# Two places moved in a selective scan: when a tile's parameters are fetched, and when ScalarE starts its output buffer

## The chip, the cores and the metric

The kernel runs on one core of a Trainium2 chip. The metric is the device time of one execution in microseconds, the median of several runs. A core has five engines with a queue of instructions each: TensorE (PE, with its weight loads shown apart as PEld), VectorE (DVE), ScalarE (ACT), GpSimd (POOL) and SyncE (SP), which here issues every DMA. The engines work on SBUF and on the accumulator memory PSUM, and they wait for one another only by semaphores.

## The reference

The program is a chain of four hybrid layers over 4 images of 64 x 64 positions and 96 channels. The change touches only the selective scans of the first two layers. A scan takes an input u, a step size delta, and two rows B and C of 16 states per position, for four directions k through the image:

```python
delta = softplus(delta + delta_bias)
def step(h, inp):
    dA = exp(dt[..., None] * A)          # A = -exp(A_logs), 16 states
    h = dA * h + (dt * ut)[..., None] * Bt
    y = einsum('bkdn,bkn->bkd', h, Ct)   # sum over the 16 states
    return h, y
y = scan(step) + D * u                   # then the four directions are added up
```

The outputs of the four directions are put back into the order of the image and summed, so the term in u is (sum of D over k) x u, once.

## The kernel before

The function selective_scan is called twice, with the tag l0s for layer 0 and l1s for layer 1. Each call handles T tiles one after the other, 6 tiles in l0s and 12 in l1s. A **tile** is 128 rows of channels over all positions. It has S **steps**: 16 in l0s (four directions, each in 4 chunks of 1024 positions) and 12 in l1s (four directions in 3 chunks of 704). A step has 16 **states**, and state i of a tile is state n = i % 16 of step s = i // 16. "State 21" below is thus state 5 of the second step.

For each state the engines do one piece of work each:

- ScalarE writes a = exp(dt x A) into one of two PSUM buffers (L720). It needs the scan two states back to be done with the buffer.
- TensorE spreads the row B over the partitions into the single PSUM buffer psB (L618), and VectorE multiplies it by du into b (L827). For the three states 5, 9 and 14 (ON_POOL) GpSimd makes that product instead (brow, L779).
- VectorE runs the recurrence (TENSOR_TENSOR_SCAN, L842).
- GpSimd multiplies the state by C into one of six buffers p (L789).
- TensorE adds p into the sum over states, psY (L628).
- SyncE fetches the C row four states ahead (L516), after GpSimd's product of this state.

TensorE's queue is in order: at each turn it does what belongs to state j (ahead_of, L631) and then adds state j - 7 (add_state, L621). At state 5 it also makes the step size of the *next* step into psB (step_size, L593, matmul at L603), from the weights wd. ScalarE turns that into softplus pieces at states 4 to 7 and GpSimd finishes them at states 6 to 9 (dt and du). GpSimd's product for state i needs the add of a state at least four before it on TensorE, since p has six buffers. VectorE adds psY into the output buffer yacc at state 5 of the next step (add_y, L845, TAKE = 5), the first time in a tile at state 21.

Two things happen once per tile:

- **Parameters.** SyncE loads parm and wd of the next tile (load_params, L496 to 498) at state 14 of the last step but one (FETCH_B, L549). TensorE waits for them at state 5 of the last step, ahead of the next tile's first step size, and VectorE waits for them at state 2 of the last step (params, L809, PARAMS = 2), where it makes A_next, dsum, scale and bias.
- **The output buffer.** The previous tile's yacc is stored to memory by SyncE in four pieces at states 6 to 9 of the first step (store_y, L507). ScalarE then writes yacc = u x dsum in four pieces, one after each of its exponentials of states 12 to 15 (BEGIN_Y, L723 to 734). The first piece waits for y_stored, y_added and u_loaded.

Tiles run in a hardware loop on TensorE, ScalarE, GpSimd and VectorE. SyncE's part is written out tile by tile. The order of every queue is written out by hand; the loops over states in the code below are unrolled.

Of the kernel before, what the change touches and what calls it, by code (L numbers as in the profile page):

```python
# [22 lines left out]
START = 20  # L23
# [7 lines left out]
class Names:  # L31
# [11 lines left out]
    def sem(self, name):  # L43
        self.sems.append(self.ctx.enter_context(self.nc.semaphore(f"{self.tag}_{name}")))
        return self.sems[-1]
# [289 lines left out]
def selective_scan(nc, tag, groups, height, width, halves, u_of, y_of, b_in, bc_in, r_in, par, wdt, sel_b,  # L335
# [4 lines left out]
    S = K * halves  # L340
# [15 lines left out]

    PROJECT, TO_X, ABS, EXP, RELU, ADD1, SUB1, LN = 5, 4, 5, 5, 7, 6, 6, 7
    REST, LOG, DT, DU = 6, 7, 8, 9
    PARAMS, TAKE, BEGIN_Y = 2, 5, 12
    PIECES = 4  # L360
    STORE_Y, FETCH_B, FETCH_R = 6, 14, 1
    per_tile = 32 * PIECES
    per_row = 16 * shared
    SPAN = 128 // shared
# [35 lines left out]
    with ExitStack() as ctx:  # L400
# [44 lines left out]
        dt_mm = sem("dt_mm")  # L445
# [30 lines left out]
        @block.sync  # L476
        def _(sp):
            sp.dma_start(selB[:], sel_b).then_inc(sel_loaded, 16)
            sp.dma_start(ident[:], ident_d).then_inc(sel_loaded, 16)

            def load_rt(g, s):

                k, c = s // halves, s % halves
                x = slice(c * C, (c + 1) * C)
                if r_rows:
                    sp.dma_start(rt[:, s % 2, :].rearrange("r (j p) -> r j p", j=r_rows),
                                 r_in[g, k].rearrange("r (j p) -> r j p", j=r_rows)[:, :, c * RP:(c + 1) * RP]).then_inc(rt_loaded[s % 2], 16)
                else:
                    sp.dma_start(rt[:, s % 2, :], r_in[g, k, :, x]).then_inc(rt_loaded[s % 2], 16)

            def load_Bt(g, s):

                k, c = s // halves, s % halves
                sp.dma_start(Bt[:, s % 2, :], b_in[g, k, :, c * C:(c + 1) * C]).then_inc(Bt_loaded[s % 2], 16)

            def load_params(j):  # L496
                sp.dma_start(parm[:], par[j]).then_inc(params_loaded, 16)
                sp.dma_start(wd[:], wdt[j]).then_inc(params_loaded, 16)

            def piece(m):  # L500
                return slice(m * L // PIECES, (m + 1) * L // PIECES)

            def load_u(g, j, m):
                for n, (s, z) in enumerate(((0, 64), (64, 128))):
                    sp.dma_start(u[s:z, piece(m)], u_of(g, j, n)[:, piece(m)]).then_inc(u_loaded, 16)

            def store_y(g, j, m):  # L507
                for n, (s, z) in ((1, (64, 128)), (0, (0, 64))):
                    sp.dma_start(y_of(g, j, n)[:, piece(m)], yacc[s:z, piece(m)]).then_inc(y_stored, 16)

            def load_c(g, i):

                k, c = i // N // halves, i // N % halves
                for q in range(shared):
                    o = (shared + q) * N + i % N
                    sp.dma_start(c_[q * SPAN:(q + 1) * SPAN, i % CB, :],  # L516
                                 bc_in[g, k, o:o + 1, c * C:(c + 1) * C].to_broadcast([SPAN, C])).then_inc(c_loaded[i % CB], 16)

            def load_brow(g, s, x):

                k, c = s // halves, s % halves
                for q in range(shared):
                    o = q * N + ON_POOL[x]
                    sp.dma_start(brow[q * SPAN:(q + 1) * SPAN, x, :],
                                 bc_in[g, k, o:o + 1, c * C:(c + 1) * C].to_broadcast([SPAN, C])).then_inc(brow_loaded[x], 16)

            def tile(g, j, nxt, before):

                t = g * 3 + j
                for i in range(I):  # L530
                    s, n = i // N, i % N
                    sp.wait_ge(p_made, START + t * I + i + 1)
                    if i + CB < I:
                        load_c(g, i + CB)
                    elif nxt:
                        load_c(nxt[0], i + CB - I)
                    if n in ON_POOL:
                        if s + 1 < S:
                            load_brow(g, s + 1, ON_POOL.index(n))
                        elif nxt:  # L540
                            load_brow(nxt[0], 0, ON_POOL.index(n))
                    if n == FETCH_R and (s + 2 < S or nxt):

                        sp.wait_ge(dt_mm, START + t * S + s + 1)
                        if s + 2 < S:
                            load_rt(g, s + 2)
                        else:
                            load_rt(nxt[0], s + 2 - S)
                    if n == FETCH_B and (s + 2 < S or nxt):  # L549

                        sp.wait_ge(b_spread, START + (t * S + s + 1) * ND)
                        if s + 2 == S:
                            load_params(nxt[1])
                        if s + 2 < S:
                            load_Bt(g, s + 2)
                        else:
                            load_Bt(nxt[0], s + 2 - S)
                    if before and s == 0 and STORE_Y <= n < STORE_Y + PIECES:

                        sp.wait_ge(y_added, START + t * S)  # L560
                        store_y(*before, n - STORE_Y)
                    if nxt and s == S - 1 and n % 2 == 0 and n < 2 * PIECES:

                        sp.wait_ge(du_made, START + t * S + S)
                        sp.wait_ge(y_started, START + PIECES * (t + 1))
                        load_u(*nxt, n // 2)

            load_params(0)
            load_rt(0, 0)
            load_Bt(0, 0)  # L570
            for m in range(PIECES):
                load_u(0, 0, m)
            for x in range(NP):
                load_brow(0, 0, x)
            for i in range(CB):
                load_c(0, i)
            load_rt(0, 1)
            load_Bt(0, 1)
            before = None
            for g in range(groups):  # L580
                for j in range(3):
                    tile(g, j, (g, j + 1) if j < 2 else (g + 1, 0) if g + 1 < groups else None, before)
                    before = (g, j)
            sp.wait_ge(y_added, START + T * S)
            for m in range(PIECES):
                store_y(*before, m)
            sp.wait_ge(y_stored, START + per_tile * T)
# [2036 lines left out]
def hybrid(nc, a, y):  # L2624

    def scratch(name, shape, dt=F32):
# [16 lines left out]
                a["L0xpar"].rearrange("k m t -> m k t"), a["identb"], b0, bc0, s0)  # L2643
    ranks_branch(nc, s0, a["identb"], r0)
    selective_scan(nc, "l0s", 2, 64, 64, 4,
                   lambda g, j, n: u0[g * 2 + n, j * 64:(j + 1) * 64, :], lambda g, j, n: y0[g * 2 + n, j * 64:(j + 1) * 64, :],
                   b0, bc0, r0,
# [7 lines left out]
    dft_rows(nc, x1, a["dftr"], f1)  # L2655
    gated_branch(nc, f1, a["dftc"], a["L1win"], a["L1cpar"], a["L1wx"], u1, z1, b1, bc1, r1)
    selective_scan(nc, "l1s", 4, HF, WF, 3,
                   lambda g, j, n: u1[g, j * 128 + n * 64:j * 128 + n * 64 + 64, :],
                   lambda g, j, n: y1[g, j * 128 + n * 64:j * 128 + n * 64 + 64, :],
# [167 lines left out]
```

## Time and profile before

| | us |
|---|---|
| median of 3 runs | 15669.01 |
| lowest and highest of them | 15659.47 and 15670.94 |
| the profiled execution, its own time | 15681.87 |
| its span in the trace | 15680.1 |
| VectorE busy | 12097.7 (77%) |
| GpSimd busy | 10832.2 (69%) |
| TensorE busy | 11127.6 (71%) |
| ScalarE busy | 6942.0 (44%) |

The two scans run from 1100 to 6370 us and from 7530 to 13190 us of the trace, two thirds of the span. Idle time is listed in the trace with the releaser, which is the instruction whose semaphore came last. Idle time of an engine that has slack costs nothing, so it has to be asked which engine has none. TensorE's clock has two levels; a granted clock of 1.00 stands for 2.4 GHz and 0.50 for 1.2 GHz.

### The profile page before, as it was taken

What the parts mean: (1) busy time and instruction counts of PE and PEld (TensorE: products, weight loads), DVE (VectorE), ACT (ScalarE), POOL (GpSimd) and SP (SyncE); (2) the same over time, 40 slices, a digit from 0 to 9 for tenths busy, and PEclk for the clock granted to TensorE, in tenths of its full rate; (3) what the DMA queues carried; (4) which work ended last, traced back from release to release, by engine and by line L of the source; (5) the groups of instructions that cost most, each with busy time, mean ns of one, the idle gap of its engine ahead of it and who ended that gap; (6) DMA issues with size and microseconds to landing.
All of it is one profiled execution on the core that took longest, in us unless ns stands there. A gap on an engine that the chain in (4) does not pass through costs nothing. (4 is left out here: it accounts for less than half of the span.)

```text
span 15680.1 us, 152765 instructions
## 1 busy us (share of the span) xinstructions
PE 11127.6 (71%) x35656; PEld 5583.8 (36%) x35656; DVE 12097.7 (77%) x11212; ACT 6942.0 (44%) x8851; POOL 10832.2 (69%) x5782
## 2 busy tenths in 40 slices
PE   6537777777777777766677777777777777668466
PEld 3322222222222222243333333333333334456255
DVE  2339999999999999644799999999999997242355
ACT  6544444444444444424444444444444444213144
POOL 0019999999999999200799999999999996004100
PEclk6769989998999999767899999999999999758765
DMA  3337777777777777432566666666666665343411
GB/s 102 99 99 190 191 192 190 193 189 194 192 193 190 194 189 192 140 101 73 150 185 185 185 185 185 184 183 184 185 184 186 184 185 164 85 136 93 101 52 45
DMA packets 1051902, 2482.60 MB, mean 158 GB/s; under 512 B 290401, under 2 KB 388969, under 8 KB 1033649
## 3 DMA queue, kind: packets, MB, share of 16 engines
q1 hardware_dynamic: 1051057, 2473.45, 59.1%
q8 instruction: 272, 4.46, 0.1%
q14 instruction: 573, 4.69, 0.1%
HBM read 2234.19 MB, written 238.73 MB: 158 GB/s over the span
## 5 line engine op out<-in xcount | busy, mean ns | idle before, releaser
L789 POOL TENSOR_TENSOR l1s_p<-l1s_h,l1s_c 128x704 f32<-128x704 f32 x2304 | 3834.4, 1699 | 189.2 <-PE l1s_psY L628 134.2
L789 POOL TENSOR_TENSOR l0s_p<-l0s_h,l0s_c 128x1024 f32<-128x1024 f32 x1536 | 3582.2, 2352 | 106.9 <-PE l0s_psY L628 76.2
L628 PE MATMUL l1s_psY<-l1s_p,l1s_ident 128*128 128x512 f32 (+1 forms) x9216 | 3437.5, 508 | 106.3 <-DVE l1s_yacc L853 92.2
L628 PE MATMUL l0s_psY<-l0s_p,l0s_ident 128*128 128x512 f32 x6144 | 3209.6, 657 | 118.4 <-DVE l0s_yacc L853 109.0
L720 ACT ACTIVATE l1s_a<-l1s_dt,l1s_A 128x704 f32<-128x704 f32 x2304 | 1954.2, 848 | 2514.2 <-DVE l1s_h L842 2507.0
L720 ACT ACTIVATE l0s_a<-l0s_dt,l0s_A 128x1024 f32<-128x1024 f32 x1536 | 1712.9, 1115 | 2525.5 <-DVE l0s_h L842 2508.7
L628 PEld LDWEIGHTS l1s_psY<-l1s_p,l1s_ident 128*128 128x128 f32 x9216 | 1735.2, 207 | 1686.7 <-issue 1376.3
L842 DVE TENSOR_TENSOR_SCAN l0s_h<-l0s_a,l0s_h,l0s_b 128x1024 f32<-128x1024 f32 x936 | 2173.9, 2343 | 0.0
L842 DVE TENSOR_TENSOR_SCAN l1s_h<-l1s_a,l1s_h,l1s_b 128x704 f32<-128x704 f32 x1248 | 2064.7, 1674 | 0.0
L628 PEld LDWEIGHTS l0s_psY<-l0s_p,l0s_ident 128*128 128x128 f32 x6144 | 1266.4, 210 | 1549.4 <-issue 1260.4
L827 DVE TENSOR_TENSOR l1s_b<-l1s_du,l1s_psB 128x704 f32<-128x704 f32 x1872 | 1627.3, 869 | 201.0 <-PE l1s_psB L618 144.0
L618 PE MATMUL l1s_psB<-l1s_Bt,l1s_selB 96*128 96x512 bf16 (+1 forms) x3744 | 915.3, 327 | 1177.0 <-DVE l1s_b L827 1145.6
L827 DVE TENSOR_TENSOR l0s_b<-l0s_du,l0s_psB 128x1024 f32<-128x1024 f32 x1248 | 1500.5, 1202 | 137.3 <-PE l0s_psB L618 103.9
L618 PE MATMUL l0s_psB<-l0s_Bt,l0s_selB 96*128 96x512 bf16 x2496 | 801.2, 404 | 1074.2 <-DVE l0s_b L827 1061.5
L842 DVE TENSOR_TENSOR_SCAN l1s_h<-l1s_a,l1s_b 128x704 f32<-128x704 f32 x624 | 995.2, 1613 | 93.3 <-ACT l1s_a L720 54.1
L2200 POOL TENSOR_TENSOR l2c_t<-l2c_t 128x384 f32<-128x384 f32 x128 | 127.5, 996 | 1201.8 <-DVE l2c_t L2191 1201.8
L618 PEld LDWEIGHTS l0s_psB<-l0s_Bt,l0s_selB 96*128 96x128 bf16 x2496 | 192.6, 101 | 2020.2 <-DVE l0s_b L827 1700.3
L618 PEld LDWEIGHTS l1s_psB<-l1s_Bt,l1s_selB 96*128 96x128 bf16 x3744 | 275.4, 100 | 1583.4 <-DVE l1s_b L827 1379.1
L748 POOL MEMSET l1s_minus<- 128x1 f32 x1 | 0.1, 99 | 1174.3 <-POOLq L49 1174.3
L748 POOL MEMSET l0s_minus<- 128x1 f32 x1 | 0.1, 99 | 1104.7 <-POOLq L49 1104.7
L842 DVE TENSOR_TENSOR_SCAN l0s_h<-l0s_a,l0s_b 128x1024 f32<-128x1024 f32 x312 | 705.2, 2277 | 53.2 <-ACT l0s_a L720 41.7
L779 POOL TENSOR_TENSOR l1s_brow<-l1s_du,l1s_brow 128x704 f32<-128x704 f32 x432 | 734.7, 1701 | 0.1
(312 smaller groups left out, 15677.7 us busy)
## 6 DMA issues: line engine op xcount, KB each, us to landing
l1s_c<-bc SPq DMA_DIRECT2D x2304, 352.0 KB, 3.7
l0s_c<-bc SPq DMA_DIRECT2D x3072, 256.0 KB, 4.3
l1s_brow<-bc SPq DMA_DIRECT2D x432, 352.0 KB, 5.0
l0s_brow<-bc SPq DMA_DIRECT2D x576, 256.0 KB, 5.3
signs<-l0a_sg SPq DMA_DIRECT2D x32, 768.0 KB, 9.7
l0b_S<-signs SPq DMA_DIRECT2D x16, 1536.0 KB, 12.3
a<-l2b_A SPq DMA_DIRECT2D x16, 1536.0 KB
l2c_A<-a SPq DMA_DIRECT2D x32, 768.0 KB, 11.2
```

Of the source, the lines that this page charges most:

```text
L618: mm = nc.tensor.matmul(psB[:, x:y], selB[:, n, :], Bt[:, s % 2, x:y], start=True, stop=True)
L628: mm = nc.tensor.matmul(psY[:, x:y], ident[:], p[:, n % PB, x:y], start=(n == 0), stop=(n == N - 1))
L720: nc.scalar.activation(a[i % AB][:, 0:C], dt[:, s % 2, :], ACT.Exp, scale=A[:, s // halves, n:n + 1]).then_inc(a_made, 1)
L748: nc.gpsimd.memset(minus1[:], -1.0).then_inc(minus1_made, 1)
L779: nc.gpsimd.tensor_tensor(brow[:, x, :], du[:, s % 2, :], brow[:, x, :], ALU.mult).then_inc(bp_made, 1)
L789: nc.gpsimd.tensor_tensor(p[:, n % PB, :], h[:, n, :], c_[:, i % CB, :], ALU.mult).then_inc(p_made, 1)
L827: nc.vector.tensor_tensor(b[:, B_SLOT[i % N], :], du[:, s % 2, :], psB[:, 0:C], ALU.mult).then_inc(b_made, 1)
L842: nc.vector.tensor_tensor_scan(h[:, n, :], a[i % AB][:, 0:C], operand, 0.0 if s % halves == 0 else h[:, n, C - 1:C], ALU.mult, ALU.add).th ...
L2200: nc.gpsimd.tensor_tensor(t3[:], t1[:], t2[:], ALU.add).then_inc(t3_made, 1)
```

## The change

The load of the next tile's parameters goes from state 14 to state 7 of the last step but one, still behind GpSimd's product of that state. It waits for dt_mm of this tile's last step size (the last reader of wd) in place of b_spread. BEGIN_Y goes from 12 to 16, so ScalarE writes the four pieces of yacc after its exponentials of states 16 to 19, which are states 0 to 3 of the tile's second step.  Nothing is added or taken away; TensorE's, VectorE's and GpSimd's queues keep their order.

```diff
-    PARAMS, TAKE, BEGIN_Y = 2, 5, 12
+    PARAMS, TAKE, BEGIN_Y = 2, 5, 16
     PIECES = 4
-    STORE_Y, FETCH_B, FETCH_R = 6, 14, 1
+    STORE_Y, FETCH_B, FETCH_R, FETCH_P = 6, 14, 1, 7
...
                             load_rt(nxt[0], s + 2 - S)
+                    if n == FETCH_P and s + 2 == S and nxt:
+
+                        sp.wait_ge(dt_mm, START + t * S + S)
+                        load_params(nxt[1])
                     if n == FETCH_B and (s + 2 < S or nxt):

                         sp.wait_ge(b_spread, START + (t * S + s + 1) * ND)
-                        if s + 2 == S:
-                            load_params(nxt[1])
                         if s + 2 < S:
```

ScalarE's queue in l0s, inside the loop over tiles, from the exponential of state 8 on. Before, the four writes of yacc stand behind states 12, 13, 14 and 15:

```order
L720 ACTIVATE l0s_a<-l0s_dt,l0s_A 128x1024 [waits l0s_h_made] x5
L734 ACTIVATE l0s_yacc<-l0s_u,l0s_dsum 128x1024 [waits l0s_u_loaded,l0s_y_added,l0s_y_stored]
L720 ACTIVATE l0s_a<-l0s_dt,l0s_A 128x1024 [waits l0s_h_made]
L734 ACTIVATE l0s_yacc<-l0s_u,l0s_dsum 128x1024
L720 ACTIVATE l0s_a<-l0s_dt,l0s_A 128x1024 [waits l0s_h_made]
L734 ACTIVATE l0s_yacc<-l0s_u,l0s_dsum 128x1024
L720 ACTIVATE l0s_a<-l0s_dt,l0s_A 128x1024 [waits l0s_h_made]
L734 ACTIVATE l0s_yacc<-l0s_u,l0s_dsum 128x1024
L720 ACTIVATE l0s_a<-l0s_dt,l0s_A 128x1024 [waits l0s_h_made,l0s_dt_made]
```

The same place now (the line numbers are two higher):

```order
L722 ACTIVATE l0s_a<-l0s_dt,l0s_A 128x1024 [waits l0s_h_made] x8
L722 ACTIVATE l0s_a<-l0s_dt,l0s_A 128x1024 [waits l0s_h_made,l0s_dt_made]
L736 ACTIVATE l0s_yacc<-l0s_u,l0s_dsum 128x1024 [waits l0s_u_loaded,l0s_y_added,l0s_y_stored]
L722 ACTIVATE l0s_a<-l0s_dt,l0s_A 128x1024 [waits l0s_h_made]
L736 ACTIVATE l0s_yacc<-l0s_u,l0s_dsum 128x1024
L722 ACTIVATE l0s_a<-l0s_dt,l0s_A 128x1024 [waits l0s_h_made]
L736 ACTIVATE l0s_yacc<-l0s_u,l0s_dsum 128x1024
L722 ACTIVATE l0s_a<-l0s_dt,l0s_A 128x1024 [waits l0s_h_made]
L736 ACTIVATE l0s_yacc<-l0s_u,l0s_dsum 128x1024
L722 ACTIVATE l0s_a<-l0s_dt,l0s_A 128x1024 [waits l0s_h_made]
L677 ACTIVATE l0s_xdt<-l0s_psB,l0s_bias,l0s_scale 128x1024 [waits l0s_dt_made,l0s_dt_mm]
```

The wait for the stores of the old yacc now stands behind the exponential that is the first of a step (it also waits for dt_made), and the last of the four writes is one exponential ahead of the work on the next step size (xdt).

SyncE's queue in l0s, around state 14 of the last step but one of the first tile. Before:

```order
L524 DMA l0s_brow<-bc 64x1024 x2
L497 DMA l0s_parm<-in_L0spar 128x80 [waits l0s_b_spread]
L498 DMA l0s_wd<-wd_signs 12x512
L494 DMA l0s_Bt<-b 96x1024
L516 DMA l0s_c<-bc 64x1024 [waits l0s_p_made]
L516 DMA l0s_c<-bc 64x1024
```

And around state 7 of that step, now:

```order
L516 DMA l0s_c<-bc 64x1024 [waits l0s_p_made]
L516 DMA l0s_c<-bc 64x1024
L497 DMA l0s_parm<-in_L0spar 128x80 [waits l0s_dt_mm]
L498 DMA l0s_wd<-wd_signs 12x512
L516 DMA l0s_c<-bc 64x1024 [waits l0s_p_made]
L516 DMA l0s_c<-bc 64x1024
```

The two small loads are issued seven states earlier, between the C rows fetched at states 7 and 8, and the load of the B rows (Bt) at state 14 no longer stands behind them.

## Rows read from the trace of the kernel before

**Rows 1.** The page, first part: busy time of each engine, share of the span, instructions.
```profile
PE 11127.6 (71%) x35656; PEld 5583.8 (36%) x35656; DVE 12097.7 (77%) x11212; ACT 6942.0 (44%) x8851; POOL 10832.2 (69%) x5782
```

**Rows 2.** Busy time by stretch, a tile each: us, PE, PEld, DVE, ACT, POOL, clock, DMA.
```profile
2822.00:3698.00 876.00, 654.45 (x1472) 244.97 (x1472) 837.60 (x484) 402.17 (x374) 855.61 (x369) 0.91 0.78 191
8450.00:8920.00 470.00, 349.74 (x1128) 175.24 (x1128) 440.76 (x364) 225.77 (x282) 453.25 (x277) 0.92 0.64 185
```

**Rows 3.** Waits in l0s, then l1s: who for whom, us in total, times, longest.
```profile
POOL l0s_p L789 <- PE l0s_psY L628: 76.2, 38, 5.5
POOL l0s_p L789 <- DVE l0s_h L842: 30.4, 19, 4.9
PE l0s_psB L603 <- DMA l0s_wd<-wd_signs: 38.2, 5, 8.2
ACT l0s_yacc L734 <- DMA y<-l0s_yacc: 65.0, 5, 14.4
...
POOL l1s_p L789 <- PE l1s_psY L628: 134.2, 56, 5.9
POOL l1s_p L789 <- DVE l1s_h L842: 55.0, 35, 3.4
PE l1s_psB L603 <- DMA l1s_wd<-in_L1wd: 61.5, 11, 6.5
ACT l1s_yacc L734 <- DMA y<-l1s_yacc: 98.2, 11, 9.9
```

**Rows 4.** Timeline of GpSimd in l0s (start, us, idle before); waits from 2910 to 2960.
```profile
2828.30 2.37 POOL L789 TENSOR_TENSOR l0s_p<-l0s_h,l0s_c 128x1024 f32<-128x1024 f32 x1 [5.26 <-PE l0s_psY L628]
...
2915.73 4.64 POOL L789 TENSOR_TENSOR l0s_p<-l0s_h,l0s_c 128x1024 f32<-128x1024 f32 x2
...
POOL l0s_p L789 <- PE l0s_psY L628: 8.4, 3, 3.9
POOL l0s_p L789 <- DVE l0s_h L842: 2.4, 2, 1.4
```

**Rows 5.** Timeline of VectorE, ScalarE and SyncE's queue in the same tile.
```profile
2822.68 0.40 DVE L816 TENSOR_SCALAR l0s_A_next<-l0s_parm 128x64 f32<-128x64 f32 x1 [5.58 <-DMA l0s_wd<-wd_signs]
2924.01 2.29 DVE L842 TENSOR_TENSOR_SCAN l0s_h<-l0s_a,l0s_b 128x1024 f32<-128x1024 f32 x1 [9.22 <-ACT l0s_a L720]
...
2921.67 1.15 ACT L734 ACTIVATE l0s_yacc<-l0s_u,l0s_dsum 128x1024 f32<-128x1024 f32 x1 [12.35 <-DMA y<-l0s_yacc]
2929.65 1.12 ACT L720 ACTIVATE l0s_a<-l0s_dt,l0s_A 128x1024 f32<-128x1024 f32 x1 [0.59 <-DVE l0s_h L842]
...
2816.59 0.58 SPq L497 DMA_DIRECT2D l0s_parm<-in_L0spar  x1
2915.92 1.23 SPq L509 DMA_DIRECT2D y<-l0s_yacc  x2
```

**Rows 6.** Waits in l1s, one tile: GpSimd and VectorE, 8445 to 8470, then 8515 to 8550.
```profile
POOL l1s_p L789 <- PE l1s_psY L628: 5.6, 1, 5.6
DVE l1s_A_next L816 <- DMA l1s_wd<-in_L1wd: 4.8, 1, 4.8
DVE l1s_b L827 <- PE l1s_psB L618: 2.2, 1, 2.2
...
POOL l1s_p L789 <- PE l1s_psY L628: 5.1, 3, 2.6
POOL l1s_p L789 <- DVE l1s_h L842: 2.7, 2, 2.1
DVE l1s_h L842 <- ACT l1s_a L720: 7.0, 1, 7.0
```

**Rows 7.** Timeline, l0s, last step but one: TensorE's last step size; GpSimd's product of state 7.
```profile
2764.08 1.87 PE L603 MATMUL l0s_psB<-l0s_rt,l0s_wd 12*128 12x512 bf16 x2 [1.05 <-DVE l0s_b L827]
2785.54 2.35 POOL L789 TENSOR_TENSOR l0s_p<-l0s_h,l0s_c 128x1024 f32<-128x1024 f32 x1
```

**Rows 8.** DMA issues in l0s: the C rows, KB each, median us from issue to landing.
```profile
l0s_c<-bc SPq DMA_DIRECT2D x2990, 256.0 KB, 4.3
```

## The prediction

> **What bounds the kernel now.** I read the busy times by engine, then one tile as a stretch, then who waits for whom, then the timeline at a tile's start. The page's first part shows VectorE at 77%, GpSimd and TensorE near 70% [rows 1], which names no bound. The stretch of one tile does: of 876 us in l0s GpSimd works 855.6, VectorE 837.6, TensorE 654.5; of 470 us in l1s GpSimd works 453.3 and VectorE 440.8 [rows 2]. GpSimd is the bound, with VectorE 18 and 12.5 us behind it. So the idle time of GpSimd is what a scan can lose: 20.4 us of that tile in l0s, 16.8 in l1s, and 106.6 and 189.2 us in the two scans as a whole [rows 3].
>
> Where does it lie? In the timeline, at the tile's start and nowhere else of weight, in two clusters that the change aims at and a third that it doesn't.
>
> The first is the parameter fetch. SyncE issues it at 2816.59, TensorE waits for wd and VectorE for parm until 2822.6 or so, VectorE 5.58 us of it [rows 5]. TensorE waited for it 5 times in l0s and 11 times in l1s, 38.2 and 61.5 us [rows 3]. The adds into psY stand behind the step size in TensorE's queue, GpSimd has no free p buffer until they are done, and so it stands still 5.26 us in l0s and 5.6 in l1s [rows 4, 6].
>
> The second is the output buffer. ScalarE ends the exponential of state 12, waits 12.35 us until the old yacc is in memory (landed at 2921.67) and holds back the exponential of state 13, for which VectorE waits 9.22 us [rows 5]; 7.0 in l1s [rows 6]. GpSimd runs on its lead, then loses 2.4 us waiting for scans and 8.4 waiting for TensorE, which spreads b only as fast as VectorE takes it: 10.8 us in five waits, the last and longest 3.9 at state 18 [rows 4]; 7.8 in l1s [rows 6].
>
> The rest, about 4 us per tile in l0s and 3.4 in l1s, lies in the first step and has other causes (20.4 - 5.3 - 10.8 and 16.8 - 5.6 - 7.8).
>
> **The change part by part.**
>
> The fetch at state 7. Nothing is added: two loads whose issues take about 1 us of SyncE's time stand between the C rows of states 7 and 8 and no longer ahead of Bt. From GpSimd's product of state 7, which ends at 2787.9 [rows 7], the same 6 us to landing (2816.59 to 2822.6) give about 2796, against a need at 2817 (2822.68 - 5.58): 21 us to spare. The stall is gone whole. The new wait on dt_mm finds its value there: the last step size ran at 2764.08 to 2765.95, 22 us before SyncE gets to it [rows 7]. Gain for GpSimd: 5.26 us x 5 tiles = 26.3 and 5.6 x 11 = 61.6, together 87.9. VectorE gains 5.58 in l0s and, with the 2.2 us for psB right behind, up to 7.0 in l1s: its lead over GpSimd grows by 0.3 and by up to 1.4 us. What that lead is worth I bound by 0 and 0.3 x 5 + 1.4 x 11 = 17 us, and take the middle, 8, since some of the 2.2 us is the ordinary wait for psB.
>
> The four writes behind states 16 to 19. The store of the old yacc is paced by GpSimd's states 6 to 9 and by SyncE, none of which the stall touches, so it still lands at about 2921.67. Without the stall VectorE is 9.22 us earlier; the exponential of state 16, at 2929.65, would start at 2920.4 and end at 2921.5 [rows 5]. The wait behind it is then 0.2 us in this tile, and some 2 where it was 14.4 [rows 3]. An exponential takes 1.12 of the 3.4 us of a state (876 / 256) and a write 1.15, so ScalarE has over 1 us to spare in each state and two buffers to work ahead in: this is hidden. The writes themselves (1.15 us each) lie where ScalarE was idle between exponentials; ahead of its work on the next step size, which comes after state 20. The reader of the new yacc is add_y at state 21, two states behind the last write, some 7 us. So VectorE's 9.22 and 7.0 us go.
>
> GpSimd lost 10.8 and 7.8 there, but can't gain more than VectorE gives: by state 18 TensorE is ready 9.2 us earlier and GpSimd would be there 10.8 us earlier, so 10.8 - 9.2 = 1.6 us stay in l0s and 7.8 - 7.0 = 0.8 in l1s. Gain: 9.2 x 5 = 46 and 7.0 x 11 = 77, together 123.
>
> The first tile of each scan has neither stall, so the counts are 5 and 11. The sum is 87.9 + 8 + 123 = 219 us. VectorE checks it: a tile of l0s without 14.8 us of stalls takes it 861, GpSimd needs 876 - 14.8 = 861 too. Both are then near the bound, and this is why more can't be had.
>
> Against the profiled execution's own time: 15681.9 - 219 = 15463. That execution is 12.9 us above the median of the runs (15669.0), so the median goes to **15450 us**, 1.4% faster.
>
> One row to weigh a rule by: GpSimd's two products in VectorE's stall took 4.64 us, 2.32 each [rows 4], and one beside running scans 2.35 [rows 7]. So they don't take turns. The Trainium skill, page "SBUF — State Buffer", section "Who interferes with whom", says that VectorE and GpSimd share a port pair under an exclusive lock when VectorE reads two inputs from SBUF, and that one input doesn't contend; here a comes from PSUM, so the trace agrees with the second half. Were the lock taken, the sum would be that of the fifth rival below.
>
> **The rivals.**
>
> *Only the first part counts (chance 0.08).* The wait for the store moves with the writes: if yacc landed some 4 us or more later against state 16 than I reckon, VectorE would be held again. For it: VectorE's lead grows, and the store follows GpSimd. Against it: 12.35 of waiting before, and four states at 3.4 us are 13.7. With all of the second part lost it is 15669 - 96 = 15573.
>
> *Only the second part counts (0.05).* The fetch is early, but TensorE or VectorE is late at the same place for something else: the step size rows rt are fetched at state 1, and in l1s VectorE already waits 2.2 us for psB there [rows 6]. Then 15669 - 123 = 15546.
>
> *More than the sum (0.06).* VectorE's restored lead also clears the first step's 4 and 3.4 us and the 1.6 and 0.8 at state 18. All idle of GpSimd at these tiles' starts gone is 20.4 x 5 + 16.8 x 11 = 287 us: 15382. Against it: in l0s VectorE would itself need 861 us.
>
> *Slower (0.02).* SyncE's new wait on dt_mm holds the C rows queued behind it. C is fetched four states ahead, 13.7 us in l0s, and lands in 4.3 [rows 8], so a wait over 9.4 us stops GpSimd. With 22 us in hand the last step size would have to come more than 31.4 us later than it does, and over 45 us later (31.4 + 219 / 16) to turn the gain round. If it came a whole step later (876 / 16 = 54.8 us), each of 16 tiles would lose 23.4 us against 13.7 won: 15669 + 16 x 9.7 = 15824.
>
> *VectorE and GpSimd take turns after all (0.02).* Each us that VectorE no longer stands still is then one in which GpSimd is held. GpSimd keeps only the difference: 16.1 - 14.8 = 1.3 us x 5 and 13.4 - 11.8 = 1.6 x 11, 24 us: 15645.
>
> *It doesn't do what it says (0.02).* The loads are issued at state 7 but VectorE's and TensorE's waits are for something that lands with the B rows, or ScalarE's for u: the time stays at 15669.
>
> **How the numbers follow.** My forecast has 0.75, 15400 to 15500 by itself: the two stalls gone, with 0 to 17 us for the lead, up to 8 either way where other tiles differ from the two shown (waits of 8.2 and 14.4 at most in l0s against 6.4 and 12.35 here), and 20 us for the median of other runs (it spanned 11 before). With half a chance of each one-sided rival taken in the range is 15400 to 15545. Faster by over 0.2%, which is about 31 us and what a measurement of this kernel can tell from no change: 0.75 + 0.08 + 0.05 + 0.06 = 0.94. Within it: 0.04. Slower: 0.02.
>
> **What would show it.** The waits of TensorE and VectorE for wd and parm vanish from the list but for the first tile of each scan; VectorE's waits for ScalarE's exponentials of 9 and 7 us vanish; ScalarE's wait for y falls from 65.0 and 98.2 us to under 15 in each scan; GpSimd's waits in all fall from 296 us to about 80, what is left lying in the first step and at state 18; a tile takes 861 and 457 us. I am wrong if the store lands well after state 16 and VectorE waits there, or if a new wait of TensorE's for VectorE comes up at states 16 to 21.

## The result, and the profile after

| | us |
|---|---|
| before, median of 4 runs | 15666.02 (15659.47 to 15670.94) |
| changed kernel, median of 4 runs | 15571.08 (15558.88 to 15586.35) |
| ratio, 95% interval | 0.994 (0.9923 to 0.9957) |
| profiled execution of the changed kernel | 15566.66, span 15564.8 |

The change makes the kernel 0.6% faster, 95 us. The prediction was 15450, 216 us less than the median before, in a range of 15400 to 15545: the direction was right, the size was missed by 121 us, and the time lies outside the range.

The page of the changed kernel, first part, answers to [rows 1]:

```profile
PE 11089.6 (71%) x35656; PEld 5567.7 (36%) x35656; DVE 12225.2 (79%) x11212; ACT 6948.6 (45%) x8851; POOL 10825.2 (70%) x5782
```

The instruction counts are the same, and GpSimd's busy time is too. VectorE's has grown by 127.5 us (12225.2 - 12097.7). This is the first surprise, since the change gives VectorE nothing new to do.

The waits answer to [rows 3] (who for whom, us in total, times, longest):

```profile
POOL l1s_p L791 <- PE l1s_psY L630: 105.1, 53, 4.5
ACT l1s_xdt L677 <- DVE l1s_bias L821: 83.3, 11, 9.0
...
POOL l0s_p L791 <- PE l0s_psY L630: 75.5, 38, 6.2
ACT l0s_xdt L677 <- DVE l0s_bias L821: 60.6, 5, 12.8
...
POOL l1s_p L791 <- DVE l1s_h L844: 16.0, 11, 2.9
...
POOL l0s_p L791 <- DVE l0s_h L844: 6.4, 8, 1.4
ACT l1s_yacc L736 <- DMA y<-l1s_yacc: 5.1, 11, 1.9
ACT l0s_yacc L736 <- DMA y<-l0s_yacc: 3.7, 3, 1.7
```

What was to vanish has vanished. TensorE's waits for wd and VectorE's for parm are gone from the list but for the first tile of each scan, and ScalarE's waits for y fell from 65.0 and 98.2 us to 3.7 and 5.1. But a new pair stands in the list: ScalarE waits 60.6 and 83.3 us for VectorE's `bias`, once a tile. And GpSimd's waits in all are 203 us (105.1 + 75.5 + 16.0 + 6.4) where about 80 were forecast.

What VectorE does there, the source view of line 818 (the clamp `min(alog, 80)`; duration in ns, shortest, median, longest) says:

```profile
L818 DVE TENSOR_SCALAR l1s_A_next<-l1s_parm x12: 195/8258/8919, 7498.8 to 12574.8; 128x64 f32<-128x64 f32 x12
L818 DVE TENSOR_SCALAR l0s_A_next<-l0s_parm x6: 196/11926/12732, 1110.4 to 5422.3; 128x64 f32<-128x64 f32 x6
```

An operation of 0.2 us lasts 12 us in l0s and 8 in l1s, and all of it counts as busy time: this line's busy time grew from 6.3 to 143.2 us, which is where VectorE's growth lies. Before, the same line had these durations:

```profile
L816 DVE TENSOR_SCALAR l1s_A_next<-l1s_parm x12: 195/196/497, 7538.5 to 12686.9; 128x64 f32<-128x64 f32 x12
L816 DVE TENSOR_SCALAR l0s_A_next<-l0s_parm x6: 195/498/895, 1109.5 to 5445.9; 128x64 f32<-128x64 f32 x6
```

The timelines of the changed kernel show what goes with it, at 2811 us, which is state 2 of the last step of an l0s tile, where the next tile's parameters are made (start, us, idle before). VectorE:

```profile
2810.11 1.20 DVE L829 TENSOR_TENSOR l0s_b<-l0s_du,l0s_psB 128x1024 f32<-128x1024 f32 x1
2811.22 12.71 DVE L818 TENSOR_SCALAR l0s_A_next<-l0s_parm 128x64 f32<-128x64 f32 x1
2823.85 0.14 DVE L819 TENSOR_REDUCE l0s_dsum<-l0s_parm 128x1 f32<-128x4 f32 x1
2823.92 0.15 DVE L820 COPY l0s_scale<-l0s_parm 128x4 f32<-128x4 f32 x1
2823.98 0.15 DVE L821 TENSOR_TENSOR l0s_bias<-l0s_parm 128x4 f32<-128x4 f32 x1
```

GpSimd:

```profile
2810.02 2.36 POOL L781 TENSOR_TENSOR l0s_brow<-l0s_du,l0s_brow 128x1024 f32<-128x1024 f32 x1
2812.35 9.23 POOL L791 TENSOR_TENSOR l0s_p<-l0s_h,l0s_c 128x1024 f32<-128x1024 f32 x4
2821.55 2.33 POOL L781 TENSOR_TENSOR l0s_brow<-l0s_du,l0s_brow 128x1024 f32<-128x1024 f32 x1
2830.05 7.01 POOL L791 TENSOR_TENSOR l0s_p<-l0s_h,l0s_c 128x1024 f32<-128x1024 f32 x3 [6.17 <-PE l0s_psY L630]
2839.53 2.34 POOL L791 TENSOR_TENSOR l0s_p<-l0s_h,l0s_c 128x1024 f32<-128x1024 f32 x1 [2.48 <-PE l0s_psY L630]
```

ScalarE and TensorE:

```profile
2824.17 1.20 ACT L677 ACTIVATE l0s_xdt<-l0s_psB,l0s_bias,l0s_scale 128x1024 f32<-128x1024 f32 x1 [12.82 <-DVE l0s_bias L821]
...
2825.43 1.04 PE L620 MATMUL l0s_psB<-l0s_Bt,l0s_selB 96*128 96x512 bf16 x2 [8.73 <-ACT l0s_xdt L677]
```

GpSimd works without a gap until 2823.88, and the clamp ends at 2823.93, 0.05 us later. It is so in all 16 places where one tile makes the parameters of the next: the clamp's end follows the end of GpSimd's last instruction in the row by 0.05 to 0.07 us, also in the two of them where GpSimd had only a short row of work ahead and the clamp lasted 2.5 and 3.0 us. GpSimd runs dry because VectorE has made no new h: 499 scans of l0s had ended when the clamp began, four more than GpSimd had multiplied, and GpSimd stopped after its 499th product. Then all wait for one another: ScalarE's xdt for the parameters, TensorE's psB and with it psY for ScalarE, GpSimd 6.17 and 2.48 us for TensorE. Before, GpSimd stood still at this moment for 5.26 us [rows 4], since its psY waited for the same DMA as the clamp, and the clamp took 0.40 us [rows 5].

The kernel before had the same thing in small. The clamp of [rows 5] lasted from 2822.68 to 2823.08, and GpSimd's last products before its gap ended at 2823.03:

```profile
2816.08 6.95 POOL L789 TENSOR_TENSOR l0s_p<-l0s_h,l0s_c 128x1024 f32<-128x1024 f32 x3
```

In all 8 of the 16 places in the kernel before where the clamp took more than 0.20 us (0.27 to 0.90), it ended 0.05 to 0.06 us after GpSimd did.

So the theory: VectorE's clamp needs a port into SBUF that GpSimd's products hold, and gets no turn between two of them. The early fetch took away the DMA wait, and with it the gap in which the clamp used to run. The Trainium skill, page "SBUF — State Buffer", section "Who interferes with whom", says that VectorE and GpSimd share one pair of ports under an exclusive lock, and that tensor_scalar and copy can want it, and a tensor_tensor with both inputs in SBUF, while a tensor_reduce never does. The trace agrees with it for tensor_scalar (12.71 us beside GpSimd, 0.20 alone), and the experiments test the other three.

### The profile page after: what moved, and what is told of

It is laid out like the page before. It is cut to its first block and busy times, and to the rows that moved or that the text cites. A ratio compares the mean times of both kernels' runs of the same rounds, so it can differ in the third digit from the quotient of the medians.

```text
span 15564.8 us, 152765 instructions
## 1 busy us (share of the span) xinstructions
PE 11089.6 (71%) x35656; PEld 5567.7 (36%) x35656; DVE 12225.2 (79%) x11212; ACT 6948.6 (45%) x8851; POOL 10825.2 (70%) x5782
## 5 line engine op out<-in xcount | busy, mean ns | idle before, releaser
L791 POOL TENSOR_TENSOR l1s_p<-l1s_h,l1s_c 128x704 f32<-128x704 f32 x2304 | 3821.0, 1689 | 121.3 <-PE l1s_psY L630 105.1
L791 POOL TENSOR_TENSOR l0s_p<-l0s_h,l0s_c 128x1024 f32<-128x1024 f32 x1536 | 3578.5, 2349 | 81.9 <-PE l0s_psY L630 75.5
```

What stands on the lines that cost most here:

```text
L791: nc.gpsimd.tensor_tensor(p[:, n % PB, :], h[:, n, :], c_[:, i % CB, :], ALU.mult).then_inc(p_made, 1)
```

## The experiments

### One part of the change at a time

e1 is the changed kernel with `BEGIN_Y` at 12 again, so that only the fetch is early:

```diff
-    PARAMS, TAKE, BEGIN_Y = 2, 5, 16
+    PARAMS, TAKE, BEGIN_Y = 2, 5, 12
```

> The changed kernel with BEGIN_Y back at 12: only the earlier fetch of the parameters is left. Three readings. (1) The prediction's sum, in which the stall for the parameters goes whole and nothing takes its place: 15669 less 96, 15573 us. (2) The port theory: the clamp of VectorE (L818, 128x64) can't start beside GpSimd's back-to-back instructions, and lasts about 12 us in each l0s tile and 8 us in each l1s tile here too, as in the changed kernel (11997 and 7529 ns); GpSimd then waits for TensorE for what it used to wait for the DMA. GpSimd's idle time at the start of a tile grows from about 7.4 to 12 us in l0s and from 9 to 9.5 us in l1s, 25 to 30 us in all, of which later waits may take a part back: 15665 to 15700 us, no gain. (3) The clamp is slow only because ScalarE now writes y at the tile's second step and its state-12 work is gone from the first: then the clamp is back at 0.3 to 0.6 us here, and the time is as in (1).

e2 is the kernel before with `BEGIN_Y = 16`, so that only ScalarE's writes are moved:

> The kernel before with BEGIN_Y = 16: only the writing of u x D moves to the tile's second step, the parameters are fetched as before. The prediction's sum for this part alone: 123 us off, 15546. The port theory: the parameters still land late, GpSimd has run dry by then, so the clamp stays at 0.3 to 0.6 us; the 5 us stall of GpSimd at the tile's start stays; y's wait shrinks from 9 and 7 us to 2 or less: about 15540 to 15550, thus faster than the changed kernel with both parts (15571). A theory in which the second part causes the long clamp: the clamp at 8 to 12 us here too, and 15570 or above.

Measured: e1 15698.44 us, ratio 1.0021 (1.0012 to 1.003) to the kernel before on the same chip (15665.77). e2 15545.96 us, ratio 0.9923 (0.9909 to 0.9936). The early fetch by itself costs 33 us, and GpSimd's waits for its products grow by 35, from 296 to 331. The moved writes by themselves bring 120 us, against 123 predicted, and e2 is faster than the changed kernel by 25 us: its slowest run took 15553, the changed kernel's fastest 15559. The clamp in e1, then in e2:

```profile
L818 DVE TENSOR_SCALAR l1s_A_next<-l1s_parm x12: 196/8212/8901, 7543.7 to 12694.8; 128x64 f32<-128x64 f32 x12
L818 DVE TENSOR_SCALAR l0s_A_next<-l0s_parm x6: 195/11614/12703, 1109.3 to 5453.8; 128x64 f32<-128x64 f32 x6
```

```profile
L816 DVE TENSOR_SCALAR l1s_A_next<-l1s_parm x12: 195/196/520, 7481.6 to 12561.3; 128x64 f32<-128x64 f32 x12
L816 DVE TENSOR_SCALAR l0s_A_next<-l0s_parm x6: 196/1032/1401, 1109.5 to 5402.3; 128x64 f32<-128x64 f32 x6
```

The long clamp goes with the early fetch and not with ScalarE's writes: the third reading of e1 is out, and the second, with its 15665 to 15700, came true. The two parts add up nearly (33 - 120 = -87, both together -95). The whole shortfall lies in the first part: it was to bring 96 us and cost 33.

### Which operations wait, and for what

e3 takes the clamp from VectorE and leaves the copy and the sum. ScalarE makes it as `80 - relu(80 - alog)` ahead of the exponential:

```diff
-                nc.vector.tensor_scalar(A_next[:], P("alog").rearrange("p (k n) -> p k n", n=N), 80.0, None, ALU.min).then_inc(a_bounded, 1)
+                nc.scalar.activation(A_next[:], P("alog").rearrange("p (k n) -> p k n", n=N), ACT.Relu, bias=top[:],
+                                     scale=-1.0).then_inc(a_bounded, 1)
...
-                nc.scalar.activation(A_next[:], A_next[:], ACT.Exp).then_inc(a_exp, 1)
+                nc.scalar.activation(A_next[:], A_next[:], ACT.Exp, bias=top[:], scale=-1.0).then_inc(a_exp, 1)
```

> The changed kernel with the clamp min(alog, 80) taken from VectorE: ScalarE makes it as 80 - relu(80 - alog), ahead of the Exp that it does anyway. The sum of d, the copy of scale (128x4, from SBUF to SBUF) and the sum bias + bias2 (two operands in SBUF) stay on VectorE. If the lock belongs to every operation that needs the port shared with GpSimd, the copy or the sum behind it takes the clamp's place at 8 to 12 us: 15560 to 15580, nothing won against 15571. If it belongs to the clamp alone (its size, its form), these stay at 0.15 us and the 120 us that are missing from the prediction come back: about 15450.

Measured: 15593.74 us, ratio 0.9955 (0.9941 to 0.9968). Nothing is won against 15571. It is 23 us slower, 14 beyond the range expected, with 219 us of waits in GpSimd against 203; why is open. The timeline of VectorE in e3:

```profile
2814.27 0.15 DVE L822 TENSOR_REDUCE l0s_dsum<-l0s_parm 128x1 f32<-128x4 f32 x1
2814.34 12.61 DVE L823 COPY l0s_scale<-l0s_parm 128x4 f32<-128x4 f32 x1
2826.86 0.15 DVE L824 TENSOR_TENSOR l0s_bias<-l0s_parm 128x4 f32<-128x4 f32 x1
```

The reduction runs through in 0.15 us beside GpSimd, and the copy of four columns behind it takes 12.61 us. So the long wait doesn't belong to the clamp, its function or its size.

e4 takes the copy too (to ScalarE) and gives the sum of the biases to GpSimd itself, so that only the reduction is left on VectorE:

```diff
-                nc.vector.tensor_copy(scale[:], P("scale"))
-                nc.vector.tensor_tensor(bias[:], P("bias"), P("bias2"), ALU.add).then_inc(params_made, 1)
+                    nc.scalar.activation(scale[:], P("scale"), ACT.Copy).then_inc(scale_made, 1)
...
+                nc.gpsimd.tensor_tensor(bias[:], P("bias"), P("bias2"), ALU.add).then_inc(params_made, 1)
```

> The changed kernel with all work on the parameters but the sum of d (a tensor_reduce) taken from VectorE: the clamp and the copy of scale are made by ScalarE, bias + bias2 by GpSimd itself, at state 12 of the last step but one. If VectorE waits for the port that it shares with GpSimd, nothing of it is left at this place: the tensor_reduce stays at 0.15 us, GpSimd's idle time at a tile's start falls from 11.5 and 9.5 us to 2 to 4 us, and the time is about 15450, what the prediction gave for both parts. If the loss comes from elsewhere (the moved writes of y, ScalarE's order, the next thing that TensorE waits for), the time stays at 15560 or above, with another wait at the tile's start.

Measured: 15455.02 us, ratio 0.9866 (0.9851 to 0.9881). That is 116 us less than the changed kernel, and about the time that was predicted.

r1 moves none of the four operations. They stand where they stood, on VectorE, but each is written as a reduction. The clamp is the min over pairs (alog, 80.0), for which the buffer is made twice as wide and filled once with 80.0:

```diff
-                nc.vector.tensor_scalar(A_next[:], P("alog").rearrange("p (k n) -> p k n", n=N), 80.0, None, ALU.min).then_inc(a_bounded, 1)
+                nc.vector.tensor_reduce(A_next[:].rearrange("p k n -> p (k n)"), parm.rearrange("p (two m) -> p m two", two=2)[:, 0:K * N, :],
+                                        mybir.AxisListType.X, ALU.min).then_inc(a_bounded, 1)
                 nc.vector.tensor_reduce(dsum[:], P("d"), mybir.AxisListType.X, ALU.add)
-                nc.vector.tensor_copy(scale[:], P("scale"))
-                nc.vector.tensor_tensor(bias[:], P("bias"), P("bias2"), ALU.add).then_inc(params_made, 1)
+                nc.vector.tensor_reduce(scale[:], P("scale").rearrange("p (k one) -> p k one", one=1), mybir.AxisListType.X, ALU.add)
+                nc.vector.tensor_reduce(bias[:], parm[:, K * N + 2 * K:PW].rearrange("p (two k) -> p k two", two=2),
+                                        mybir.AxisListType.X, ALU.add).then_inc(params_made, 1)
```

> The changed kernel with VectorE's four parameter operations at the same place, but all four as tensor_reduce: the clamp is the min over pairs (alog, 80.0) beside it in the same buffer, scale is the sum over one element, bias the sum over the pair (bias, bias2). Nothing moves to another engine. If the long clamp is a matter of the operation's form (tensor_scalar and copy need the port that GpSimd's products hold, a reduction reads one stream and doesn't), all four take 0.2 us or less each and the time is that of e4, 15455 (15445 to 15470). If any VectorE operation that reads and writes SBUF beside GpSimd's burst is held up by its output or its place, the first of the four takes 8 to 12 us again: about 15571 to 15595.

Measured: 15445.94 us, ratio 0.9863 (0.9848 to 0.9878). The timeline of VectorE in r1, and GpSimd's beside it:

```profile
2802.34 0.28 DVE L820 TENSOR_REDUCE l0s_A_next<-l0s_parm 128x64 f32<-128x128 f32 x1
2802.53 0.14 DVE L822 TENSOR_REDUCE l0s_dsum<-l0s_parm 128x1 f32<-128x4 f32 x1
2802.60 0.14 DVE L823 TENSOR_REDUCE l0s_scale<-l0s_parm 128x4 f32<-128x4 f32 x1
2802.66 0.15 DVE L824 TENSOR_REDUCE l0s_bias<-l0s_parm 128x4 f32<-128x8 f32 x1
```

```profile
2801.43 9.33 POOL L793 TENSOR_TENSOR l0s_p<-l0s_h,l0s_c 128x1024 f32<-128x1024 f32 x4
```

Four VectorE operations that read the same buffer and write the same places run while GpSimd is at its products, none over 0.3 us; the clamp takes 0.28 or 0.29 us in every tile. GpSimd's groups in r1 (last number: idle before, then by releaser):

```profile
L793 POOL TENSOR_TENSOR l1s_p<-l1s_h,l1s_c 128x704 f32<-128x704 f32 x2304 | 3814.4, 1682 | 38.3 <-PE l1s_psY L631 22.7 <-DVE l1s_h L848 14.2 <-issue 0.9
L793 POOL TENSOR_TENSOR l0s_p<-l0s_h,l0s_c 128x1024 f32<-128x1024 f32 x1536 | 3577.3, 2348 | 25.5 <-PE l0s_psY L631 19.2 <-DVE l0s_h L848 5.7 <-issue 0.5
```

Its waits are 64 us in all, against 203 in the changed kernel.

t1 is r1 with the sum of the biases as a tensor_tensor again, ahead of the reductions:

```diff
+                nc.vector.tensor_tensor(bias[:], P("bias"), P("bias2"), ALU.add)
                 nc.vector.tensor_reduce(A_next[:].rearrange("p k n -> p (k n)"), parm.rearrange("p (two m) -> p m two", two=2)[:, 0:K * N, :],
```

> r1 with one operation turned back: bias + bias2 as a tensor_tensor with both operands in SBUF (128x4), put ahead of the three reductions. If two operands from SBUF need the shared port too, this sum of 4 columns takes 8 to 12 us and the time is 15570 to 15600. If only the forms with one operand and a fast mode (tensor_scalar, copy) need it, it takes 0.15 us and the time is 15455.

Measured: 15571.54 us, ratio 0.9945 (0.9931 to 0.9959). One operation of four columns costs 126 us of the kernel. The source view in t1:

```profile
L820 DVE TENSOR_TENSOR l1s_bias<-l1s_parm x12: 164/8862/8878, 7487.7 to 12564.1; 128x4 f32<-128x4 f32 x12
L820 DVE TENSOR_TENSOR l0s_bias<-l0s_parm x6: 163/12658/12666, 1107.7 to 5404.4; 128x4 f32<-128x4 f32 x6
```

So clamp, copy and sum of two SBUF operands all wait for what GpSimd holds; the reduction doesn't. This is the division that the Trainium skill, page "SBUF — State Buffer", section "Who interferes with whom", makes. The runs show which forms wait and until when; that the thing held is a port is that section's explanation, which no trace shows by itself.

### One gap is enough

h1 is the changed kernel with nothing rewritten, and one wait more on GpSimd, in the last step but one ahead of the product of state 15:

```diff
+                    if i == I - N - 1 and not last:
+                        pool.wait_ge(params_made, START + t + 2)
                     pool.wait_ge(h_made, START + t * I + i + 1)
```

> The changed kernel, all operations as they are, with one wait added: GpSimd waits for the end of VectorE's parameter work (params_made) ahead of its product of state 15 of the last step but one, about where it stands when VectorE comes to the clamp. If the clamp is held up only because GpSimd's instructions follow each other without a gap, one gap lets it in: the clamp takes at most what is left of one GpSimd instruction (0.3 to 2.4 us), GpSimd loses 1 to 2 us a tile at this wait in place of 12 and 8 later on: 15455 + 16 x 1 to 2 = 15470 to 15490. If the clamp is long for another reason (its own data, the DMA that has just landed), the wait makes both engines stand for its full 12 and 8 us: 15571 or more.

Measured: 15464.1 us, ratio 0.9871 (0.9856 to 0.9886). A wait put on the engine that bounds the scan makes the kernel 107 us faster. VectorE's clamp in h1, and GpSimd at the wait:

```profile
2800.43 0.18 DVE L820 TENSOR_SCALAR l0s_A_next<-l0s_parm 128x64 f32<-128x64 f32 x1
```

```profile
2801.06 9.31 POOL L793 TENSOR_TENSOR l0s_p<-l0s_h,l0s_c 128x1024 f32<-128x1024 f32 x4 [1.92 <-DVE l0s_bias L823]
```

The clamp takes 0.18 us here, since GpSimd already stands. In six of the 16 places it began inside GpSimd's last product ahead of the wait, took up to 1.21 us, and again ended 0.05 us after that product. GpSimd loses 1.92 us here and 20.7 in the 16 tiles, and r1, which doesn't pay them, is 18 us faster. The time is 6 us below the range expected. That the operation's own data are slow is out.

### What the early fetch is worth without the lock, and a control

r1y is r1 with `BEGIN_Y` at 12: the first part alone, as the prediction priced it.

> r1 with BEGIN_Y back at 12: the earlier fetch alone, with parameter operations that need no shared port. The prediction priced this part alone at 96 us off, 15573, and e1 gave 15698 for it with the clamp as it is. If the port is all that was missing from the prediction's first part: 15560 to 15590. If the earlier fetch was worth less than 96 us even without it (the waits for y grow and take it back): 15590 to 15650.

Measured: 15573.12 us, ratio 0.9942 (0.9928 to 0.9956), 88 us less than before (15661.38; the interval is 69 to 113) against 96 predicted. The reasoning on the stall held for a kernel in which the parameter operations cost nothing; e1 shows what it is worth with them.

c1 is the kernel before with r1's reductions.

> The kernel before, with r1's four reductions in place of VectorE's parameter operations and nothing else changed. r1 was 125 us faster than the changed kernel. If that gain belongs to the meeting of the clamp with GpSimd's burst, there is hardly anything to win here, since the late landing of the parameters lets GpSimd run dry first: the clamp was 581 and 270 ns on average, 5 x 0.3 us at most comes off, so 15655 to 15670. If the reductions are cheaper for another reason (a faster start of the tile in any case), part of the 125 us comes off here too: 15640 or below.

Measured: 15665.32 us, ratio 1.0 (0.9991 to 1.0009). The same edit that brings 125 us behind the early fetch brings nothing that can be measured without it. The wait costs time only where the operation meets GpSimd's unbroken run of work.

| kernel | fetch | writes | parameters by reductions | us | less than before |
|---|---|---|---|---|---|
| before | late | state 12 | no | 15666 | |
| c1 | late | state 12 | yes | 15665 | 4 |
| e1 | early | state 12 | no | 15698 | -33 |
| r1y | early | state 12 | yes | 15573 | 88 |
| e2 | late | state 16 | no | 15546 | 120 |
| changed | early | state 16 | no | 15571 | 95 |
| r1 | early | state 16 | yes | 15446 | 215 |

(Each difference is to the kernel before as measured beside that run; it gave 15661 to 15669.) r1 beats both kernels: 1.4% faster than before, 0.8% faster than the changed one.

## Why the prediction was right and wrong

- **What bounds the kernel: right.** GpSimd's idle time was the measure of what can be won. When r1 takes GpSimd's waits from 296 to 64 us (about 80 were forecast), the kernel is 215 us faster.
- **ScalarE's writes of y, 123 us: right.** e2 measured 120. ScalarE's waits for y fell to 8.8 us in all, and VectorE's waits for exponentials from 41.7 and 54.1 us to 4.3 and none. In the tile whose parameters are made at 2811 the first write stands behind the exponential of state 16 and waits 1.33 us, where 0.2 was reckoned:

```profile
2920.94 1.15 ACT L736 ACTIVATE l0s_yacc<-l0s_u,l0s_dsum 128x1024 f32<-128x1024 f32 x1 [1.33 <-DMA y<-l0s_yacc]
```

- **The early fetch, "The stall is gone whole", 87.9 us and 8 for VectorE's lead: this step failed.** The DMA part of it held: the loads are issued at 2785.29 in place of 2816.59, nobody waits for them, and SyncE's new wait on dt_mm costs nothing, as the issue stands right behind the fetch of the C rows:

```profile
2785.29 0.58 SPq L497 DMA_DIRECT2D l0s_parm<-in_L0spar  x1
```

  But the sum put at nothing the four VectorE operations that stand behind the DMA. The first of them reads 0.40 us in [rows 5], but there GpSimd fell idle 0.35 us after it began, for the same DMA. With the DMA wait gone they met a GpSimd that is busy without a gap, and the first of them lasted 12 and 8 us. So the stall wasn't gone whole: another took its place. Instead of -96 us the part measured +33 (e1), and with the operations as reductions -88 (r1y). The difference of those two, 121 us, is as large as the miss. Whether the 8 us for VectorE's lead are real can't be told from runs this close.
- **The rule that was weighed was the right one, on the wrong instructions.** The prediction looked at the scans, whose a comes from PSUM, found that they don't take turns with GpSimd, and stopped. It didn't ask the same of the small operations that the change moves into GpSimd's busy time. It also gave the rule without its condition: the Trainium skill, page "SBUF — State Buffer", section "Who interferes with whom", says that an operation with one SBUF input keeps clear of GpSimd only outside the modes that use both ports, which a tensor_scalar or a copy can enter. With "one input doesn't contend" the clamp and the copy look safe; they lasted 12.71 us (changed kernel) and 12.61 us (e3). Nor is it so that the engines wait for one another only by semaphores, as the section on the chip above has it: this wait has no semaphore, and the trace shows it as busy time.
- **"VectorE and GpSimd take turns after all" (15645, chance 0.02)** came from the same rule, but for the scans, and as a matter of taking turns. There are no turns here: the operation waits until GpSimd has run dry. The scans (2.34 us) and GpSimd's products (2.35 us) take the same in both kernels.
- **"Only the second part counts" (15546)** is what came nearest in kind: the early fetch was lost to something late at the same place. It was priced with the stall staying as it was, and not with a worse one in its place, so the measured time is 25 us above it.
- **Why not worse.** A clamp of 12 us doesn't cost 12 us a tile. In that time GpSimd works off the four states that VectorE is ahead. What it loses is the wait behind: 6.17 + 2.48 us at 2811, where 5.26 stood before.

## What to carry to other kernels

Before a wait is taken away, look at what the other engines do during it: small operations behind it may have been cheap only because a neighbour stood still for the same cause. When VectorE's small operations (copies, tensor_scalar, sums of two SBUF operands) have to run beside a GpSimd that is never idle, write them as reductions (r1), give them to other engines (e4), or make GpSimd pause for them once (h1); that they are small doesn't help. The sign is a tiny operation whose duration differs from one time to the next, ending just after GpSimd falls idle. It was there in the kernel before: 0.20 to 0.90 us on one line.

## What the runs showed of the hardware

- **What GpSimd holds is not handed over between its instructions.** The clamp began at 2811.22 inside one GpSimd instruction and let five more go by before it ended at 2823.93; the ends of the first five instructions gave it no turn, and only that of the sixth, with nothing behind it, did. The Trainium skill, page "SBUF — State Buffer", section "Who interferes with whom", says that whoever comes first holds the pair for its whole instruction; the wait seen here is longer than that, the rest of an unbroken row of them. A short gap is enough, such as this one of 0.65 us in the changed kernel, in which GpSimd waited for TensorE:

```profile
11187.41 3.02 DVE L818 TENSOR_SCALAR l1s_A_next<-l1s_parm 128x64 f32<-128x64 f32 x1
...
11191.03 1.67 POOL L791 TENSOR_TENSOR l1s_p<-l1s_h,l1s_c 128x704 f32<-128x704 f32 x1 [0.65 <-PE l1s_psY L630]
```

  The clamp got in at its start, and the copy and the sum were done before it ended. In h1 stops of about 0.5 us held all that was left of the four operations. A shorter gap wasn't tried.
- **GpSimd isn't slowed by the waiting VectorE:** its products take 2.31 us each during the clamp (9.23 for four), against 2.33 beside r1's reductions (9.33 for four).
- **A reduction over pairs is a cheap way round:** the clamp of 64 columns takes 0.28 us as a min over pairs against 0.20 us as a tensor_scalar that waits for nothing, and the copy and the sum take 0.14 to 0.16 us in either form.
